# A transformer layer on eight cores: first tile of x loaded ahead, weight loads and the reload spread with it, and identity matmuls in the layer norm's gaps

## The chip, the cores and the metric

The program runs on the 8 NeuronCores of one Trainium2 chip. Cores 0 to 3 are one die, cores 4 to 7 the other. Every core does the same work on its own batch entry (2048 rows of 4096 numbers); no core talks to another. The metric is device time in microseconds (us) of the slowest core. A lower number is better.

## What is computed

Per core: a layer norm of x, then attention (32 query heads, 16 key and value heads, causal) and a quantised feed-forward product on the normed rows, and both are added to x.

```python
def _layernorm(x, axis=-1, eps=1e-5):
    m = jnp.mean(x, axis=axis, keepdims=True)
    v = jnp.var(x, axis=axis, keepdims=True)
    return (x - m) / jnp.sqrt(v + eps)
...
        q = (x @ Wq.T + bq).reshape(B, T, N_HEADS, HEAD_DIM)
        k = (x @ Wk.T + bk).reshape(B, T, N_KV_HEADS, HEAD_DIM)
        v = (x @ Wv.T + bv).reshape(B, T, N_KV_HEADS, HEAD_DIM)
        ...
        scores = jnp.einsum('bgkqd,bkld->bgkql', q, k) * SCALE
        scores = jnp.where(causal, scores, jnp.float32(-jnp.inf))
        w = jax.nn.softmax(scores, axis=-1)
        out = jnp.einsum('bgkql,bkld->bgkqd', w, v)
...
        x_scales = jnp.max(jnp.abs(xf), axis=-1, keepdims=True) / 127.0
        x_int8 = jnp.clip(jnp.round(xf / x_scales), -128, 127).astype(jnp.int8)
        y = jnp.einsum('mk,nk->mn', x_int8.reshape(-1, K), w_int8, preferred_element_type=jnp.int32).astype(jnp.float32)
        y = (y * matmul_out_scale[0]).astype(jnp.float16)
        out = y * weight_scale * x_scales_h[:, :, None]
...
    xn = _layernorm(x, axis=-1)
    x = x + _L0_attn_ref(xn, ...) + _L0_ffn_ref(xn, ...)
```

## The kernel before

**Tiles.** The 2048 rows of a core are 16 tiles (`tt` = 0 to 15) of 128 rows by 4096 columns in float32, 2 MB each. `xT` keeps the normed, transposed x of all tiles in bf16. Weights come in 64 blocks `b` (`wqkv`, 128 output columns each, in the order K, V, Q, Q of head group 0, then of group 1, and so on); a block is 2 MB of float32 in HBM that the DMA casts to 1 MB of bf16, loaded by POOL's queue in eight pieces (`load_w`) into one of the four parts of `W`. x is loaded by SP's queue (`load_x`).

**Slots.** The products are cut into slots, `pj_ps` in the trace: 256 slots of the projections, then 128 of the feed-forward, 32 matmuls of 128x512 each (the V blocks: 128 of 128x128). Each slot runs in quarters, and between them stand the scores (`s_ps`) and values (`o_ps`) of two attention items. Items alternate between a short row of keys and a long one; the probabilities of an item, `p_sm` or `p_big`, go through a DMA transpose on SP's queue to `pt_sm` or `pt_big` before PE can use them in `values`.

**The ramp.** Slots 0 to 11 run in the layer norm. For each tile: DVE takes the statistics (`stats`, eight `BATCH_NORM_STATS2`), ACT the square root, DVE two small steps (`scale_shift`), and ACT scales the tile into `xT` (`normalise`, counted by `norm_done`). PE transposes it in 32 matmuls into four banks `tr_ps`, and ACT (three banks) and DVE (one) copy them back into `xT` (`evac_x`). ACT normalises tile tt + 1 only after it has copied tile tt. PE runs slot 0 behind tile 4, slot 1 behind tile 5, slot 2 behind tile 6, none behind tile 7, slot 3 behind tile 8, and so on; slots 9 to 11 follow tile 15. Slot 0 needs weight block 0, slot 1 block 1, slot 2 block 2; block 3 is needed at slot 12.

**Buffers and waits of the ramp.** x tiles land in three buffers: `x_t0`, `x_t1`, and the last eighth of `xTf`, which is the place that tiles 14 and 15 take up in `xT`. `X_BUF` says which tile uses which; a load waits until the tile that had the buffer has been normalised. SP issues the first tile in four pieces, then tile 1, two small loads (`bqk_sb`, `mos_sb`, both counted by `const_ld`), tile 2, and then each further tile when its buffer is free. DVE waits for `const_ld` before its first statistics. POOL issues weight blocks 0 to 3 when `norm_done` is 1, 2, 4 and 7.

**The reload.** The quantised, transposed x was stored to HBM (`s_xqT`) during the attention. Around slot 256 it is loaded back over `xT`, 1 MB for each of the 16 tiles, in four pieces by POOL's queue (`load_xq`). Tiles 0 to 3 are gated by counts of `sc_done` (attention items scored; two items per slot): the first and the second item of slot 253, the second of slot 254 and the first of slot 255; every tile from 4 on is issued as a whole at the first item of slot 256 - 4 + tt. The last 24 items run beside feed-forward slots 0 to 11. In that stretch SP's queue also loads and stores the strips of the output (`xst`, `ast`, `out`), in line with the DMA transposes.

**Lines.** `load_x` is L244, `load_w` L387, `load_xq` L398, `transpose_x` L463, the statistics L659, the square root L597, the normalising L601, the copies L593 and L673, projection slots L503 and L499, feed-forward slots L511, scores L535, values L555, the DMA transposes L296, L299 and L302.

Of the kernel before, what the change touches and what calls it, by code (L numbers as in the profile page):

```python
# [11 lines left out]
AF = mybir.ActivationFunctionType  # L12
# [5 lines left out]
NT = T // 128  # L18
# [11 lines left out]
RAMP_SLOTS = 12  # L30
FFN0 = 256
# [39 lines left out]
def build_nc():  # L71
# [14 lines left out]
    with ExitStack() as es:  # L86
# [80 lines left out]
        nmr_done = semaphore("nmr")  # L167
        norm_done = semaphore("norm")
        tr_done = semaphore("tr")
        ev_act = semaphore("ev_act")  # L170
# [38 lines left out]

        X_BUF = [0, 1, 2, 0, 1, 2, 0, 1, 2, 0, 1, 2, 0, 1, 0, 1]  # L210

# [28 lines left out]
        def _(sp):  # L240
# [95 lines left out]
            for j in range(4):  # L336
                sp.dma_start(out=x_in(0)[:, j * 1024:(j + 1) * 1024],
                             in_=x[0:128, j * 1024:(j + 1) * 1024]).then_inc(x0_ld[j], 16)
            load_x(1)
            sp.dma_start(out=bqk_sb[:], in_=bqk[:]).then_inc(const_ld, 16)  # L340
            sp.dma_start(out=mos_sb[:], in_=mos_rep[:]).then_inc(const_ld, 16)
            for tt in range(2, NT):
                load_x(tt)
# [40 lines left out]
        def _(gp):  # L384
# [10 lines left out]

            def load_xq(tt):
                for i in range(4):
                    gp.dma_start(out=xT[:, tt, 8 * i:8 * i + 8, :],  # L398
                                 in_=s_xqT[tt][:, i * 1024:(i + 1) * 1024].rearrange("p (k m) -> p k m", k=8)
                                 ).then_inc(xq_ld[tt], 16)  # L400

            for b in range(4):
                gp.wait_ge(norm_done, (1, 2, 4, 7)[b])
                for j in range(8):
                    load_w(b, j)
# [18 lines left out]
            for i in range(4):  # L424
                gp.wait_ge(sc_done, 2 * (FFN0 - 4 - RAMP_SLOTS) + i + 1)
                load_sub(0, i, w_ld[0])
            for tt in range(4):
                gp.wait_ge(pj_done, slot_of(15, 3, 0) + 1)
                gp.wait_ge(sc_done, 2 * (FFN0 - 3 - RAMP_SLOTS) + (1, 2, 4, 5)[tt])
                load_xq(tt)  # L430
            gp.wait_ge(pj_done, FFN0)
            for i in range(4):
                load_sub(1, i, sub1_ld[i])
            for tt in range(4, NT):
                gp.wait_ge(pj_done, slot_of(15, 3, tt // 4) + 1)
                gp.wait_ge(sc_done, 2 * (FFN0 - 4 + tt - RAMP_SLOTS) + 1)
                load_xq(tt)
            gp.wait_ge(pv_done, N_ITEMS)
# [16 lines left out]
        def _(pe):  # L455
            def transpose_x(tt):
                for bg in range(4):
                    if tt >= 1 and bg < 3:
                        pe.wait_ge(ev_act, 3 * (tt - 1) + bg + 1)
# [100 lines left out]
            def ramp_slot(G):  # L560
# [4 lines left out]
                for qd in range(4):  # L565
                    quarter(G, qd)

            for tt in range(NT):
                pe.wait_ge(norm_done, tt + 1)
                transpose_x(tt)  # L570
                if tt >= 4 and tt % 4 < 3:
                    ramp_slot(3 * (tt // 4 - 1) + tt % 4)
# [16 lines left out]
        def _(act):  # L589
# [9 lines left out]
            def normalise(tt):  # L599
                act.wait_ge(nmr_done, tt + 1)  # L600
                act.activation(xT[:, tt, :, :].rearrange("p k m -> p (k m)"), x_in(tt), AF.Identity,  # L601
                               bias=nmr[:, tt:tt + 1], scale=rstd[:, tt:tt + 1]).then_inc(norm_done, 1)

            def quantise(h):
                t, o = quant_step(h)
# [29 lines left out]

            act.wait_ge(const_done, 1)
            sqrt_var(0)
            for tt in range(NT):
                normalise(tt)
                if tt + 1 < NT:  # L640
                    sqrt_var(tt + 1)
                evac_x(tt)
# [8 lines left out]
        def _(v):  # L651
# [114 lines left out]
            v.wait_ge(const_done, 1)  # L766
            v.wait_ge(const_ld, 32)
            stats(0)
            scale_shift(0)
            for tt in range(NT):  # L770
                if tt + 1 < NT:
                    stats(tt + 1)
                    scale_shift(tt + 1)
                evac_x(tt)
                if tt >= 5 and (tt - 1) % 4 < 3:
                    evac_slot(3 * ((tt - 1) // 4 - 1) + (tt - 1) % 4)
# [65 lines left out]
```

## Time and profile before

| | us |
|---|---|
| median of the runs | 3390.41 |
| lowest run | 3382.69 |
| the profiled execution | 3408.72 |
| its span on the slowest core, core 7 | 3407.0 |
| PE busy in that span | 3259.0 (96%) |
| DVE busy | 1836.8 (54%) |
| ACT busy | 816.3 (24%) |

The profile is of one execution, on its slowest core. The engines are PE (matmuls), PEld (PE's weight loads), DVE, ACT, POOL and SP; a name with a q behind it (SPq) is the engine's instruction queue. The page gives busy times by engine, the clock that PE was granted (1.00 is full speed, 2.4 GHz; 0.50 is 1.2 GHz), the busy share of the 16 DMA engines, and the chain of work that ended last. A share of busy time is an average over the whole run; the change touches the first 230 us and some 200 us around 2400 to 2600, so the rows below are taken from these stretches.

### The profile page before, as it was taken

The numbers are of one execution on the slowest core, as the hardware profiler recorded it, in microseconds if no ns is written. First come the engines' busy times: TensorE is split into PE (matmuls) and PEld (weight loads), VectorE is DVE, ScalarE is ACT, GpSimd is POOL, SyncE is SP. The second block draws the span as 40 slices with busy tenths as digits, with TensorE's granted clock in tenths as the row PEclk, the third lists the DMA queues.
The fourth block names the chain that finished last, engine by engine and source line by source line (L and its number), as shares of the span: only waits on it lengthen the run. The fifth ranks groups of instructions, "written<-read, shape, count | busy, mean of one in ns | idle before, by whom it ended". The sixth has DMA issues, their size and how long they took to land.

```text
span 3407.0 us, 67910 instructions; the slowest of 8 cores (3350.0 to 3407.0 us)
## 1 busy us (share of the span) xinstructions
PE 3259.0 (96%) x24576; PEld 1891.8 (56%) x24576; DVE 1836.8 (54%) x3286; ACT 816.3 (24%) x914; POOL 316.9 (9%) x604
## 2 busy tenths in 40 slices
PE   3699999999999999999999999999878999999999
PEld 3456575765656566575675756656434444444444
DVE  5435566566566566566566556655444443343443
ACT  5532332332332332332333233232211000000000
POOL 1000111111111111111111111111210000000000
PEclk8788999999999999999999999999889999999999
DMA  8545888879878978988977987988898444434433
GB/s 243 158 92 100 131 129 161 138 129 152 142 130 154 140 135 146 154 131 139 157 133 138 156 133 133 157 135 133 181 194 241 136 165 167 155 126 167 168 113 109
DMA packets 894852, 502.66 MB, mean 148 GB/s; under 512 B 677184, under 2 KB 810304, under 8 KB 891712
## 3 DMA queue, kind: packets, MB, share of 16 engines
q1 hardware_dynamic: 812368, 380.84, 51.6%
q0 software_dynamic: 82160, 117.48, 21.3%
q8 instruction: 206, 3.38, 0.4%
q14 instruction: 118, 0.97, 0.1%
HBM read 305.16 MB, written 83.89 MB: 114 GB/s over the span
## 4 chain that ended last, share of the span: by engine, by line
PE 84%; DMA 7%; SPq 4%; DVE 2%; ACT 1%; issue 1%; POOL 0%; DVEq 0%; ACTq 0%; POOLq 0%
PE pj_ps L503 36%; PE pj_ps L511 23%; PE pj_ps L499 12%; PE o_ps L555 7%; PE s_ps L535 6%; DMA pt_big<-p_big 3%; DMA W<-wqkv 1%; DMA out<-xst 1%; DVE ngm L726 1%; SPq L299 1%; SPq L296 1%; SPq L260 1%; SPq L302 1%; DVE bn L659 1%; SPq L286 1%
## 5 line engine op out<-in xcount | busy, mean ns | idle before, releaser
L503 PE MATMUL pj_ps<-xT,W 128*128 128x512 bf16 x6144 | 1415.3, 385 | 19.4 <-DMA W<-wqkv 17.7
L503 PEld LDWEIGHTS pj_ps<-xT,W 128*128 128x128 bf16 x6144 | 603.3, 99 | 730.5 <-issue 91.9
L511 PE MATMUL pj_ps<-W,xT 128*128 128x512 bf16 x4096 | 896.5, 381 | 4.9 <-DMA W<-wf 2.6
L726 DVE TENSOR_REDUCE ngm<-s_ps 128x1 f32<-128x128 f32 (+15 forms) x512 | 661.3, 1292 | 54.3 <-DVE s_ps L724 2.3
L511 PEld LDWEIGHTS pj_ps<-W,xT 128*128 128x128 bf16 x4096 | 402.6, 98 | 492.6 <-issue 17.6
L732 DVE RECIPROCAL rcp<-o_ps 128x1 f32<-128x1 f32 x512 | 86.2, 168 | 799.7 <-PE o_ps L555 799.6
L499 PE MATMUL pj_ps<-W,xT 128*128 128x128 bf16 x8192 | 485.6, 221 | 2.2 <-DMA W<-wqkv 2.2
L499 PEld LDWEIGHTS pj_ps<-W,xT 128*128 128x128 bf16 x8192 | 474.2, 99 | 15.8 <-issue 3.2
L387 POOL DMA_DIRECT2D W<-wqkv x512 | 270.4, 533 | 2110.1 <-PE s_ps L535 1393.7
L628 ACT ACTIVATE p_big<-s_ps,ngm 128x1024 bf16<-128x1024 f32 (+7 forms) x256 | 189.7, 741 | 1153.2 <-DVE ngm L726 1060.6
L535 PE MATMUL s_ps<-kT,qT 128*128 128x512 bf16 (+3 forms) x1280 | 322.7, 350 | 5.4 <-ACT p_big L628 3.8
L622 ACT ACTIVATE p_sm<-s_ps,ngm 128x128 bf16<-128x128 f32 (+7 forms) x256 | 189.7, 741 | 482.7 <-DVE ngm L726 447.4
L748 DVE TENSOR_SCALAR y<-pj_ps,mos_sb 128x512 f16<-128x512 f32 x128 | 96.0, 750 | 365.8 <-PE pj_ps L511 365.7
L633 ACT ACTIVATE p_big<-s_ps,ngm 128x1024 bf16<-128x1024 f32 x256 | 283.5, 1108 | 23.6 <-DMA pt_big<-p_big 23.4
L555 PE MATMUL o_ps<-v,pt_big 128*128 128x129 bf16 x3200 | 233.5, 222 | 45.9 <-DMA pt_big<-p_big 45.6
L555 PEld LDWEIGHTS o_ps<-v,pt_big 128*128 128x128 bf16 x3200 | 205.7, 98 | 97.6 <-issue 55.1
L738 DVE SCALAR_TENSOR_TENSOR at_st<-o_ps,rcp,bvt 128x128 f32<-128x128 f32 x512 | 179.6, 351 | 92.1 <-DVE rcp L732 91.8
L724 DVE TENSOR_TENSOR s_ps<-s_ps,cmask 128x128 f32<-128x128 f32 x512 | 150.1, 293 | 19.3 <-PE s_ps L535 12.8
L535 PEld LDWEIGHTS s_ps<-kT,qT 128*128 128x128 bf16 x1280 | 109.9, 98 | 59.7 <-issue 14.7
L750 DVE TENSOR_TENSOR xst<-xst,ast 128x512 f32<-128x512 f32 x128 | 87.5, 684 | 83.7 <-DMA ast<-s_at 83.7
L555 PE MATMUL o_ps<-v,pt_sm 128*128 128x129 bf16 x1152 | 108.5, 220 | 1.9 <-DMA pt_sm<-p_sm 1.9
L555 PEld LDWEIGHTS o_ps<-v,pt_sm 128*128 128x128 bf16 x1152 | 84.1, 98 | 46.9 <-issue 4.5
(44 smaller groups left out, 979.1 us busy)
## 6 DMA issues: line engine op xcount, KB each, us to landing
W<-wqkv POOLq DMA_DIRECT2D x512, 128.0 KB, 3.9
s_at<-at_st SPq DMA_DIRECT2D x512, 64.0 KB, 3.2
Wf<-x SPq DMA_DIRECT2D x128, 256.0 KB, 3.7
xst<-x SPq DMA_DIRECT2D x128, 256.0 KB, 2.8
ast<-s_at SPq DMA_DIRECT2D x128, 256.0 KB, 3.2
out<-xst SPq DMA_DIRECT2D x128, 256.0 KB, 2.1
W<-wf POOLq DMA_DIRECT2D x7, 4096.0 KB, 13.4
x_t<-x SPq DMA_DIRECT2D x11, 2048.0 KB, 12.6
```

What stands on the lines that cost most here:

```text
L387: gp.dma_start(out=W[:, w_slot(b), 4 * j:4 * j + 4, :], in_=wqkv[b][:, j * 512:(j + 1) * 512].rearrange("p (k m) -> p k m", k=4)).then_inc ...
L499: ins = pe.matmul(ps[:, qd * 128:(qd + 1) * 128], xT[:, 4 * tc + qd, k, :], W[:, w_slot(4 * g + kind), k, :], start=(k == 0), stop=(k == N ...
L503: ins = pe.matmul(ps[:], W[:, w_slot(4 * g + kind), k, :], xT[:, 4 * tc:4 * tc + 4, k, :], start=(k == 0), stop=(k == NK - 1))
L511: ins = pe.matmul(ps[:], xT[:, tt, k, :], wb[:, :, k, :], start=(k == 0), stop=(k == NK - 1))
L535: ins = pe.matmul(s_ps[:, base + c0:base + c0 + cw], qT[head][:, qt * 128:(qt + 1) * 128], kT[g % 2][:, c0:c0 + cw], start=True, stop=True)
L555: ins = pe.matmul(o_ps[:, 0:129], src[:, j * 128:(j + 1) * 128], vv[g % 2][:, j, 0:129], start=(j == order[0]), stop=(j == order[-1]))
L622: act.activation(p_sm[:, 0:nl], s_ps[:, 1024:1024 + nl], AF.Exp, bias=ngm[:, n % 4:n % 4 + 1]).then_inc(exB_done, 1)
L628: act.activation(p_big[:, 1024:nl], s_ps[:, 1024:nl], AF.Exp, bias=ngm[:, n % 4:n % 4 + 1]).then_inc(exB_done, 1)
L633: act.activation(p_big[:, 0:1024], s_ps[:, 0:1024], AF.Exp, bias=ngm[:, n % 4:n % 4 + 1]).then_inc(exA_done, 1)
L724: v.tensor_tensor(dg, dg, cmask[:], ALU.add).then_inc(mk_done, 1)
L726: v.reduce_max(ngm[:, n % 4:n % 4 + 1], s_ps[:, base:base + nl], AXX, negate=True).then_inc(mx_done, 1)
L738: v.scalar_tensor_tensor(at_st[n % 4][:], o_ps[:, 0:128], rcp[:, n % 2:n % 2 + 1], bvt[g % 2][:], ALU.mult, ALU.add).then_inc(o_done, 1)
```

## The change

Five edits, all in the ramp but one:

1. **x.** SP loads tile 1 only when the second piece of tile 0 has landed, and tile 2 when the fourth has; the two small loads come behind tile 2. The order of buffers is 0, 2, 1 throughout, so that tile 14 reuses the buffer of tile 11 and tile 15 that of tile 12 (before: of tiles 12 and 13). DVE waits for `const_ld` only at tile 5, no longer ahead of the first statistics.
2. **The first tile.** ACT loads its table by a square root of a constant before any data is there. Tile 0 is normalised in four pieces, and PE starts on each piece (`norm0_done`).
3. **Weights.** POOL issues blocks 0 to 3 at `norm_done` 1, 3, 5 and 9.
4. **Identity matmuls.** PE multiplies the identity by itself into the unused bank `o_ps`: 120 times at the start, and 60 times ahead of the transposes of each of tiles 1 to 4.
5. **The reload.** Pieces of tiles 0 to 3 are spread at three per item over six items; of a tile from 4 on two pieces are issued at the first item of its slot and two at the second.

```diff
-        X_BUF = [0, 1, 2, 0, 1, 2, 0, 1, 2, 0, 1, 2, 0, 1, 0, 1]
+        X_BUF = [0, 2, 1, 0, 2, 1, 0, 2, 1, 0, 2, 1, 0, 2, 1, 0]
...
+            sp.wait_ge(x0_ld[1], 16)
             load_x(1)
+            sp.wait_ge(x0_ld[3], 16)
+            load_x(2)
             sp.dma_start(out=bqk_sb[:], in_=bqk[:]).then_inc(const_ld, 16)
             sp.dma_start(out=mos_sb[:], in_=mos_rep[:]).then_inc(const_ld, 16)
-            for tt in range(2, NT):
+            for tt in range(3, NT):
                 load_x(tt)
...
-                gp.wait_ge(norm_done, (1, 2, 4, 7)[b])
+                gp.wait_ge(norm_done, (1, 3, 5, 9)[b])
...
-            for tt in range(4):
+            for i in range(16):
                 gp.wait_ge(pj_done, slot_of(15, 3, 0) + 1)
-                gp.wait_ge(sc_done, 2 * (FFN0 - 3 - RAMP_SLOTS) + (1, 2, 4, 5)[tt])
-                load_xq(tt)
+                gp.wait_ge(sc_done, 2 * (FFN0 - 3 - RAMP_SLOTS) + 1 + 3 * i // 8)
+                load_xq(i // 4, i % 4)
...
                 gp.wait_ge(pj_done, slot_of(15, 3, tt // 4) + 1)
-                gp.wait_ge(sc_done, 2 * (FFN0 - 4 + tt - RAMP_SLOTS) + 1)
-                load_xq(tt)
+                for i in range(4):
+                    gp.wait_ge(sc_done, 2 * (FFN0 - 4 + tt - RAMP_SLOTS) + 1 + i // 2)
+                    load_xq(tt, i)
...
+            def keep_busy(n):
+                for _ in range(n):
+                    pe.matmul(o_ps[:, 0:128], ident[:], ident[:], start=True, stop=True)
+
+            keep_busy(120)
             for tt in range(NT):
-                pe.wait_ge(norm_done, tt + 1)
+                if 1 <= tt < 5:
+                    keep_busy(60)
                 transpose_x(tt)
...
+            def normalise_first():
+                act.wait_ge(nmr_done, 1)
+                for bg in range(4):
+                    ins = act.activation(xT[:, 0, 8 * bg:8 * bg + 8, :].rearrange("p k m -> p (k m)"),
+                                         x_in(0)[:, bg * 1024:(bg + 1) * 1024], AF.Identity,
+                                         bias=nmr[:, 0:1], scale=rstd[:, 0:1])
+                    if bg < 3:
+                        ins.then_inc(norm0_done, 1)
+                ins.then_inc(norm_done, 1)
...
+            act.activation(amx[:, 0:1], eps_sb[:], AF.Sqrt)
             sqrt_var(0)
...
-            v.wait_ge(const_ld, 32)
             stats(0)
...
+                if tt == 5:
+                    v.wait_ge(const_ld, 32)
```

SP's queue from its first instruction, before (`x_t` and `xTf` are the buffers of x, and the semaphore in brackets is what the row waits for):

```order
L337 DMA x_t<-x 128x1024 x4
L244 DMA x_t<-x 128x4096
L340 DMA bqk_sb<-bqk 128x48
L341 DMA mos_sb<-mos_rep 128x1
L244 DMA xTf<-x 128x4096
L244 DMA x_t<-x 128x4096 [waits s_norm] x2
```

and of the change:

```order
L338 DMA x_t<-x 128x1024 x4
L245 DMA xTf<-x 128x4096 [waits s_x0_ld1]
L245 DMA x_t<-x 128x4096 [waits s_x0_ld3]
L344 DMA bqk_sb<-bqk 128x48
L345 DMA mos_sb<-mos_rep 128x1
L245 DMA x_t<-x 128x4096 [waits s_norm]
L245 DMA xTf<-x 128x4096 [waits s_norm]
```

Tiles 1 and 2 now wait for pieces of tile 0 (`s_x0_ld1`, `s_x0_ld3`), and the small loads stand behind both; nothing new stands between the tiles from 3 on.

PE from its first matmul, before (the transposes of tile 0 and the first two banks of tile 1):

```order
L463 MATMUL tr_ps<-ident,xT 128x128 [waits s_const,s_norm]
L463 MATMUL tr_ps<-ident,xT 128x128 x31
L463 MATMUL tr_ps<-ident,xT 128x128 [waits s_norm,s_ev_act]
L463 MATMUL tr_ps<-ident,xT 128x128 x7
L463 MATMUL tr_ps<-ident,xT 128x128 [waits s_ev_act]
```

and of the change:

```order
L578 MATMUL o_ps<-ident 128x128 [waits s_const]
L578 MATMUL o_ps<-ident 128x128 x119
L471 MATMUL tr_ps<-ident,xT 128x128 [waits s_norm0]
L471 MATMUL tr_ps<-ident,xT 128x128 x7
L471 MATMUL tr_ps<-ident,xT 128x128 [waits s_norm0]
L471 MATMUL tr_ps<-ident,xT 128x128 x7
L471 MATMUL tr_ps<-ident,xT 128x128 [waits s_norm0]
L471 MATMUL tr_ps<-ident,xT 128x128 x7
L471 MATMUL tr_ps<-ident,xT 128x128 [waits s_norm]
L471 MATMUL tr_ps<-ident,xT 128x128 x7
L578 MATMUL o_ps<-ident 128x128 x60
L471 MATMUL tr_ps<-ident,xT 128x128 [waits s_norm,s_ev_act]
```

The identity matmuls stand ahead of the tile that they precede and wait for nothing but the constants.

POOL's queue at the reload, before (the last pieces of part 0 of the first feed-forward weights, then tiles 0 and 1 of the reload):

```order
L393 DMA W<-wf 128x1024 [waits s_sc] x3
L398 DMA xT<-s_xqT 128x1024 [waits s_pj,s_sc]
L398 DMA xT<-s_xqT 128x1024 x3
L398 DMA xT<-s_xqT 128x1024 [waits s_pj,s_sc]
L398 DMA xT<-s_xqT 128x1024 x3
```

and of the change (tiles 0 to 3, the next part of the weights, and tile 4):

```order
L397 DMA W<-wf 128x1024 [waits s_sc] x3
L401 DMA xT<-s_xqT 128x1024 [waits s_pj,s_sc] x16
L397 DMA W<-wf 128x1024 [waits s_pj]
L397 DMA W<-wf 128x1024 x3
L401 DMA xT<-s_xqT 128x1024 [waits s_pj,s_sc]
L401 DMA xT<-s_xqT 128x1024 [waits s_sc] x3
```

The number of pieces and their order are the same; each now has a wait of its own.

## Rows read from the trace of the kernel before

**Rows 1.** Span and granted clock by die, median of four cores each.
```profile
die 0 (median of its cores): 3366.7 us, clock 0.985
die 1 (median of its cores): 3394.4 us, clock 0.975
```

**Rows 2.** Windows: us; busy PE, PEld, DVE, ACT, POOL (count); clock, DMA share, GB/s.
```profile
24.00:31.00 7.00, 0.00 (x0) 0.00 (x0) 5.02 (x12) 5.21 (x3) 0.00 (x0) 1.00 0.01 5
31.00:110.00 79.00, 38.67 (x387) 32.66 (x388) 46.12 (x91) 47.72 (x37) 17.07 (x32) 0.75 1.01 264
110.00:230.00 120.00, 106.87 (x900) 70.92 (x899) 50.92 (x96) 56.87 (x42) 8.47 (x16) 0.80 0.42 111
```

**Rows 3.** Chain, 0 to 400 us: start us, us, what.
```profile
60.18 48.79 DMA W<-wqkv
...
166.50 10.46 DMA x_t<-x
...
244.31 4.20 PE pj_ps L503 x16
...
371.04 3.45 PE pj_ps L503 x16
```

**Rows 4.** Timeline, 0 to 60 us: start, us, engine, line, what [idle before, releaser].
```profile
19.75 4.84 DVE L659 BATCH_NORM_STATS2 bn<-x_t 128x6 f32<-128x512 f32 x8 [17.86 <-DMA mos_sb<-mos_rep]
...
25.14 1.28 ACT L597 ACT_TABLE_LOAD   x1 [25.14 <-DVE mean L662]
...
27.37 3.80 ACT L601 ACTIVATE xT<-x_t,nmr,rstd 128x4096 bf16<-128x4096 f32 x1 [0.63 <-DVE nmr L668]
...
31.31 3.57 PE L463 MATMUL tr_ps<-ident,xT 128*128 128x128 bf16 x32 [31.31 <-ACT xT L601]
```

**Rows 5.** Loads of x, 0 to 2.9 us: from issue to landing.
```profile
DMA to landing us min/median/max: 4.2/7.2/9.4
```

**Rows 6.** Weight block 2: its eight issues (ns each, first, last start), landing.
```profile
L387 POOL DMA_DIRECT2D W<-wqkv x8: 532/572/604, 56.6 to 60.2; - x8
...
DMA to landing us min/median/max: 22.5/34.0/48.8
```

**Rows 7.** DMA queues, 31 to 110 us: packets, MB, share of 16 engines.
```profile
q1 hardware_dynamic: 1151, 16.78, 59.3%
q0 software_dynamic: 4397, 4.01, 41.6%
```

**Rows 8.** Timeline of PE, 64 to 120 us.
```profile
76.64 1.95 PE L463 MATMUL tr_ps<-ident,xT 128*128 128x128 bf16 x32
...
109.11 9.84 PE L503 MATMUL pj_ps<-xT,W 128*128 128x512 bf16 x32 [17.68 <-DMA W<-wqkv]
```

**Rows 9.** Windows of core 3 (die 0), 200 to 300 us.
```profile
200.00:300.00 100.00, 99.18 (x828) 60.23 (x826) 54.54 (x98) 26.16 (x31) 7.74 (x15) 1.00 0.67 109
```

**Rows 10.** Windows of core 7 (die 1), 200 to 300 us.
```profile
200.00:300.00 100.00, 98.28 (x568) 50.65 (x567) 35.05 (x63) 20.06 (x23) 8.47 (x16) 0.81 0.46 75
```

**Rows 11.** Chain, 2405 to 2450 us.
```profile
2413.61 16.44 DMA pt_big<-p_big
```

**Rows 12.** PE's waits, 2400 to 2610 us: line waited for: total us, times, longest.
```profile
PE o_ps L555 <- DMA pt_big<-p_big: 41.6, 18, 8.2
```

**Rows 13.** Timeline of POOL, 2499 to 2516 us: the reload.
```profile
2500.36 2.12 POOL L398 DMA_DIRECT2D xT<-s_xqT  x4 [9.46 <-PE s_ps L535]
```

**Rows 14.** Timeline of SP's queue, 2499 to 2516 us.
```profile
2501.07 1.23 SPq L299 DMA_TRANSPOSE pt_big<-p_big  x1
2502.39 3.86 SPq L302 DMA_TRANSPOSE pt_big<-p_big  x1
...
2514.09 1.21 SPq L299 DMA_TRANSPOSE pt_big<-p_big  x1
```

**Rows 15.** DMA queues, 2440 to 2600 us: packets, MB, share of 16 engines.
```profile
q1 hardware_dynamic: 36512, 17.98, 55.6%
q0 software_dynamic: 4416, 13.63, 36.7%
```

More of the change, by code:

```diff
@@ L168, in build_nc @@
         norm_done = semaphore("norm")
+        norm0_done = semaphore("norm0")
         tr_done = semaphore("tr")
@@ L394, in load_sub, with load_xq @@
                              in_=src[:, j, 8 * i:8 * i + 8, :]).then_inc(sem, 16)
[L396 to L400, printed above, removed]
+            def load_xq(tt, i):
+                gp.dma_start(out=xT[:, tt, 8 * i:8 * i + 8, :],
+                             in_=s_xqT[tt][:, i * 1024:(i + 1) * 1024].rearrange("p (k m) -> p k m", k=8)
+                             ).then_inc(xq_ld[tt], 16)
             for b in range(4):
-                gp.wait_ge(norm_done, (1, 2, 4, 7)[b])
+                gp.wait_ge(norm_done, (1, 3, 5, 9)[b])
                 for j in range(8):
@@ L457, in transpose_x @@
                 for bg in range(4):
+                    if tt == 0 and bg < 3:
+                        pe.wait_ge(norm0_done, bg + 1)
+                    elif bg == 3 or tt >= 1 and bg == 0:
+                        pe.wait_ge(norm_done, tt + 1)
                     if tt >= 1 and bg < 3:
@@ L636, in _ @@
             act.wait_ge(const_done, 1)
+            act.activation(amx[:, 0:1], eps_sb[:], AF.Sqrt)
             sqrt_var(0)
             for tt in range(NT):
-                normalise(tt)
+                if tt == 0:
+                    normalise_first()
+                else:
+                    normalise(tt)
                 if tt + 1 < NT:
```

## The prediction, made blind

> **What bounds the kernel now.** I read the page first: PE is busy for 3259.0 of 3407.0 us, so a change that takes no matmul away can only win where PE stands still or is slow. The spans by core come next: die 1 is 28 us longer than die 0, at a lower mean clock [rows 1], so the time is set by a core of die 1. Then the windows of the ramp. From 24 to 31 us the DMA engines move next to nothing (share 0.01), from 31 to 110 us they are full (1.01), and from 110 to 230 us PE is busy for 107 of 120 us [rows 2]. So the ramp has three parts: a start that waits, a stretch bound by DMA, and a stretch bound by PE. The chain says what joins the last two: PE's slot 2 starts at 109.11 us after 17.68 us of idleness, released by weight block 2 [rows 8], whose last piece takes 48.8 us from issue to landing [rows 3, 6]. Everything behind slot 2 is PE in order, so what slot 2 gains, the end gains.
>
> The hole at 24 to 31 us comes from the first tile. DVE starts its statistics at 19.75 us, released by the small load `mos_sb` and not by x [rows 4]; the tile is normalised by 27.37 + 3.80 = 31.2 us [rows 4], and only that lets tile 3 and weight block 0 be issued. Tiles 1 and 2 have landed by then, and nothing is in flight.
>
> **The first tile.** Its four pieces are issued by 2.4 us and the slowest lands after 9.4 us at most [rows 5], at 11.8 us. The last two statistics are 2 of 8 in 4.84 us, 1.2 us: 13.0. From the end of the statistics (24.6) to the scaling (27.37) pass 2.8 us, of which 1.28 us are the table load [rows 4] that now lies ahead of the data: 1.5 us remain, 14.5. Four pieces of together 3.8 us: 18.3 us instead of 31.2. Tile 2 lands around 25 us as now, so tile 3 and block 0 are in flight behind it and the hole of 7 us closes. What the wait of tile 1 for a piece of tile 0 costs lies behind the bytes of tile 0, which go first on the same queue today.
>
> **Block 2 and slot 2.** From 31 to 110 us x takes 59.3% of the engines for 8 tiles, 0.593 x 79 / 8 = 5.9 us a tile, and the weights 41.6% for 4 blocks, 8.2 us a block [rows 7]. Until 109 us tiles 3 to 10 and blocks 0 to 2 are done: 8 x 5.9 + 3 x 8.2 = 71.5 us; the remaining 6.5 us of these 78 belong to block 3. The later gates of blocks 1 and 2 cost nothing while their queue still works on the block ahead, which a latency of 48.8 us for a block that takes 8.2 us says it does. Block 3 now waits for tile 8, which stands behind slot 2, so its 6.5 us leave the stretch. Slot 2 then starts between 109 - 7 = 102 us (only the hole closes) and 95.5 us (block 3's share goes too). Between the ends I take 99, a gain of **10 us**, because the 16 engines do not finish evenly. Slots 0 and 1 and the transposes are ready before: PE waits 17.68 us now.
>
> The DMA row says that a weight block beside x gets far less than its size asks for: in 79 us the queue q0 moved 4.01 MB in 4397 packets, q1 16.78 MB in 1151 [rows 7]. The Trainium skill (DMA: Bandwidth & Descriptors, "SWDGE vs HWDGE vs iDMA") says that within a DMA engine the two kinds of queue are served in turn; by that rule blocks issued 13 us sooner draw their turns 13 us sooner, and slot 2 would start at 96 us, near the lower end. The trace has blocks and tiles interleaved, which agrees, but cannot show the turns.
>
> **Behind slot 2.** 120 us follow until slot 12, as now. Tile 14's load is the last releaser there, 10.46 us from the end of tile 12's scaling [rows 3]; with the new buffer order it starts a tile sooner. PE idles 13 us in the whole stretch [rows 2] and most of it is the wait for tiles 8 and 12 to be scaled, which stays. I take **1 us**.
>
> **Identity matmuls.** 32 transposes of the same size take 3.57 us at the low clock [rows 4] and 1.95 us at full [rows 8], 0.11 and 0.06 us each. 120 of them end between 9 and 15.3 us, before the first scaled piece at 15.5 us. 60 take 3.7 to 6.7 us, with the transposes 5.6 to 10.3 us, against a tile each 9 us or so (5.9 us of x and part of a block): at the worst 1 us late per tile, covered by the wait for block 2. Warm transposes save up to 1.6 us per tile, covered by the same. Without that cover (block 2 early) they would win up to 4 x 1.6 = 6 us or lose up to 4 us. I take **0**.
>
> **The reload.** In 2440 to 2600 us a slot takes 13.0 us (the transposes of two long items are issued at 2501.07 and 2514.09 [rows 14]), and PE waits 41.6 us in total for `pt_big` [rows 12]. A tile's four pieces are issued at 2500.36 us, just ahead of the transposes [rows 13, 14]. But the engines are full: 55.6 + 36.7 = 92.3% [rows 15]. Another order can win 7.7% of 160 us, 12 us, and the bytes stay. The two delayed pieces come at the second item, some 4 us later, still inside the 9 us in which the transposes are under way. At worst they are in the way of the short item too: half a tile of the reload is 0.367 x 160 / 13 / 2 = 2.2 us, times 12 slots 27 us. Near neither end, I take 0 for the steady slots. The burst ahead of them, with a wait of 16.44 us for one transpose [rows 11], has eight pieces at once now and six then two later: 2 x 1.1 us and a little, **3 us**.
>
> **Sum.** -10 - 1 - 0 - 3 = -14 us. Against the profiled execution, 3408.7 us, that is 3394.7; the median of the runs shown, 3390.4, lies 18.3 us below the profiled one, so the forecast is **3376.4 us**.
>
> **Rivals.**
> - *Block 2 no earlier.* Tiles are also issued 13 us sooner, keep the engines full, and block 2, behind a later gate, lands at 109 us. For it: blocks are starved beside x [rows 6, 7]. Against it: only three buffers exist and the total work until then is 71.5 us. Only 4 us remain: 3386.
> - *More.* Block 2 at 95.5 us (3.5 us more), the early tiles warm (2 us), and the reload's order worth its 12 us: 3376 - 16 = 3360. For it: the 16.44 us stall [rows 11] is more than the mean transpose costs. Against it: full engines.
> - *Slower: the granted clock.* Core 7 runs at 0.81 from 200 to 300 us, core 3 at 1.00 [rows 9, 10], and half a slot takes 4.20 us against 3.45 [rows 3]: 18% of each us. The identity matmuls set all 8 cores to work at once at 2 us, and the ramp's matmuls are closer together. If that makes the 0.81 stretch of the slowest die longer by 150 us, it costs 27 us: 3403. It decides from 14 / 0.18 = 78 us on. Against it: the identity matmuls end where PE idles anyway, and cores of die 0 did the same ramp at 1.00. The Trainium skill (TensorE: Matmul & The Clock Gate, "Part 1: The HAM clock gate (the "warmup" mystery)") has a limiter that takes a whole die to 13/16 once three of its cores run dense matmuls, and holds it while the load lasts. By that rule both dies would be at 0.81 throughout, with half slots of 4.20 us; the trace agrees in the number, and not in that it holds: the same core's half slot is 3.45 us at 371 us [rows 3].
> - *Slower at the reload.* The second pieces delay the short items by half their bound: +13 us, 3390, no change.
>
> **Chances.** The forecast 0.45 (its own range 3368 to 3384), block 2 no earlier 0.20, more 0.15, clock 0.12, reload 0.08. The range 3358 to 3402 takes in the bounds of the ramp (6.5 us) and of the reload, and leaves out part of "more" and of the clock. A change of 2%, 68 us, is about the least that a measurement of this kernel can tell from none. No sum of the ramp reaches it: PE needs 107 us of its last 120 and the DMA 71.5 of its 78. Faster by over 2%: 0.02; slower by over 2%, which takes a stretch at 0.81 some 450 us longer: 0.03; within 2%: 0.95.
>
> **What would show it.** The DMA share from 24 to 31 us near 1; tile 0 scaled by 18 us; block 2 landed and slot 2 started at 95 to 102 us, slot 12 about 11 us sooner than at 229; the waits for `pt_big` from 2400 to 2600 us near 40 us in total. Wrong if slot 2 starts at 105 us or later, if the waits for `pt_big` change by more than 12 us, or if the 0.81 stretch of the slowest die is longer by 80 us.

## The result, and the profile after

| | before | changed |
|---|---|---|
| median, us | 3383.38 | 3368.21 |
| lowest, us | 3376.82 | 3362.87 |
| profiled execution, span of the slowest core, us | 3407.0 | 3372.8 |

The ratio is 0.9954, with a 95% interval of 0.9939 to 0.9968: the change saves some 15 us, under half a per cent, clear of noise and far inside 2%. (Disturbed executions, in which one die runs much longer at a low clock, are left out of the ratios.)

The first windows of the changed kernel, core 2, have the columns of [rows 2]: us; busy time of PE, PEld, DVE, ACT, POOL; clock; DMA share; GB/s.

```profile
24.00:31.00 7.00, 0.82 (x9) 0.85 (x10) 5.95 (x12) 6.22 (x5) 0.00 (x0) 0.78 1.04 293
31.00:89.00 58.00, 41.22 (x526) 35.79 (x524) 33.95 (x67) 37.54 (x29) 8.47 (x16) 0.85 1.00 266
89.00:194.00 105.00, 91.65 (x898) 63.12 (x899) 54.76 (x105) 60.20 (x44) 12.70 (x24) 0.93 0.55 152
```

The hole is gone: from 24 to 31 us the DMA engines are full (1.04) where they stood at 0.01. The stretch that they bound ends at 89 us, and the one that PE bounds takes 105 us where core 7 took 120. The timeline of the same core shows the start, against [rows 4]:

```profile
1.97 1.28 ACT L661 ACT_TABLE_LOAD   x1 [1.97 <-DVE ident L793]
2.04 9.45 PE L578 MATMUL o_ps<-ident 128*128 128x128 bf16 x120 [2.04 <-DVE ident L793]
...
10.86 1.29 DVE L687 BATCH_NORM_STATS2 bn<-x_t 128x6 f32<-128x512 f32 x2 [0.24 <-DMA x_t<-x]
...
13.65 4.63 ACT L621 ACTIVATE xT<-x_t,nmr,rstd 128x1024 bf16<-128x1024 f32 x4 [0.63 <-DVE nmr L696]
...
18.35 0.33 SPq L245 DMA_DIRECT2D x_t<-x  x1
...
18.91 4.37 POOL L391 DMA_DIRECT2D W<-wqkv  x8 [17.60 <-ACT xT L621]
...
30.18 3.57 PE L471 MATMUL tr_ps<-ident,xT 128*128 128x128 bf16 x32 [6.52 <-ACT xT L615]
```

Tile 0 is scaled at 18.3 us; tile 3 and weight block 0 go out at once (31.3 us before). Weight block 2 and the slots that wait for weights, against [rows 6, 8]:

```profile
L391 POOL DMA_DIRECT2D W<-wqkv x8: 532/571/604, 56.6 to 60.3; - x8
...
DMA to landing us min/median/max: 13.5/20.4/28.9
```

```profile
76.09 8.77 PE L507 MATMUL pj_ps<-W,xT 128*128 128x128 bf16 x128 [6.32 <-DMA W<-wqkv]
...
89.32 8.75 PE L511 MATMUL pj_ps<-xT,W 128*128 128x512 bf16 x32 [2.68 <-DMA W<-wqkv]
```

Block 2 is issued at the same time as before, 56.6 us, and lands 28.9 us after its last issue instead of 48.8: the block ahead of it was out sooner. PE's idleness ahead of slot 2 falls from 17.7 to 2.7 us.

At the reload these rows show no gain. PE's waits from 2360 to 2570 us, and the chain's two transposes ahead of slot 256:

```profile
PE o_ps L563 <- DMA pt_big<-p_big: 46.9, 15, 7.0
```

```profile
2368.41 16.07 DMA pt_big<-p_big
2398.05 17.10 DMA pt_big<-p_big
```

That is 46.9 us against 41.6 [rows 12], in as long a stretch, and stalls of 16 and 17 us where one of 16.4 us stood [rows 11].

One profile of either kernel is one execution, and the first one of the kernel before had die 1 at 0.81 in the ramp. So the experiments below are read by four marks, each the mean over the eight cores of what their timelines show: the start of slot 2, of slot 12 (the first `s_ps` matmul), the time between them, and the time from the evacuation of slot 252 to that of feed-forward slot 12. Ratios are to the kernel before, timed on the same chip, and go by the slowest core. The last column goes by all cores at full clock: it takes the dies on which each of the four cores has a mean granted clock of 0.982 or more, and gives their mean span in the kernel before minus that in this kernel, in us, both on the same chip, with a 95% interval.

| kernel | slot 2 | slot 12 | 2 to 12 | slot 252 to f.-f. 12 | ratio [95%] | mean span gained |
|---|---|---|---|---|---|---|
| before, second profile | 103.6 | 212.6 | 109.0 | 199.1 | 0.9987 [0.9970, 1.0003] | 1.6 ± 1.9 |
| changed | 92.6 | 196.2 | 103.6 | 198.8 | 0.9954 [0.9939, 0.9968] | (not recorded) |
| changed, again | 94.0 | 197.6 | 103.6 | 199.2 | 0.9940 [0.9923, 0.9957] | 17.7 ± 2.0 |
| changed, no identity matmuls | 92.8 | 196.7 | 103.9 | 196.7 | 0.9927 [0.9907, 0.9947] | 20.0 ± 2.5 |
| changed, old reload | 92.8 | 196.7 | 103.9 | 204.7 | 0.9954 [0.9933, 0.9975] | 12.4 ± 2.2 |
| before, new reload alone | 103.3 | 212.6 | 109.3 | 200.9 | 0.9991 [0.9976, 1.0005] | 4.6 ± 2.4 |
| before, small loads' wait moved | 96.0 | 204.5 | 108.5 | 203.5 | 0.9980 [0.9955, 1.0005] | 9.4 ± 2.4 |
| changed, old buffers | 93.3 | 199.6 | 106.3 | 199.2 | 0.9950 [0.9931, 0.9968] | 16.4 ± 2.0 |
| changed, small loads' wait put back | 107.7 | (0.81) | | | 0.9966 [0.9935, 0.9997] | -1.1 ± 3.5 |
| changed, old gates | 95.4 | (0.81) | | | 0.9944 [0.9915, 0.9972] | 12.7 ± 2.9 |
| changed, tile 8 held | 86.3 | 192.7 | 106.4 | 201.6 | 0.9920 [0.9902, 0.9937] | 23.8 ± 2.0 |
| no identity, tile 8 held | 82.3 | (0.81) | | | 0.9896 [0.9850, 0.9942] | 24.5 ± 3.6 |
| no identity, tiles 7 and 8 held | 79.4 | 189.8 | 110.4 | 195.3 | 0.9868 [0.9837, 0.9898] | 25.2 ± 3.4 |

In the three rows marked (0.81) some cores ran at that clock behind slot 2, so no mean is given.

Four kernels were timed on one chip on which the kernel before itself ran at a lowered clock more often than they did: the wait put back, the old gates, and the two without identity matmuls in which tiles are held. In the executions that their ratios use, 90 of 152 cores of the kernel before had a mean clock under 0.982, and at least one in every execution; of these four kernels 12 of 40, 34 of 56, 2 of 16 and 4 of 40. So their ratios hold some of the clock, in their favour, and for them the last column is the one to read.

### The profile page after: what moved, and what is told of

It is laid out like the page before. It is cut to its first block, busy times and chain, and to the rows that moved or that the text cites. A ratio compares the mean times of both kernels' runs of the same rounds, so it can differ in the third digit from the quotient of the medians.

```text
span 3372.8 us, 68460 instructions; the slowest of 8 cores (3337.4 to 3372.8 us)
## 1 busy us (share of the span) xinstructions
PE 3237.7 (96%) x24682; PEld 1898.2 (56%) x24936; DVE 1837.1 (54%) x3286; ACT 817.5 (24%) x918; POOL 317.1 (9%) x604
## 4 chain that ended last, share of the span: by engine, by line
PE 81%; DMA 8%; SPq 7%; DVE 2%; issue 1%; ACT 1%; POOL 0%; DVEq 0%; ACTq 0%; POOLq 0%
PE pj_ps L511 34%; PE pj_ps L519 24%; PE pj_ps L507 11%; PE o_ps L563 6%; PE s_ps L543 6%; DMA pt_big<-p_big 4%; SPq L300 2%; DMA out<-xst 1%; SPq L261 1%; DVE ngm L754 1%; SPq L303 1%; SPq L297 1%; SPq L287 1%; DMA W<-wqkv 1%; DMA xTf<-x 1%
## 5 line engine op out<-in xcount | busy, mean ns | idle before, releaser
L511 PE MATMUL pj_ps<-xT,W 128*128 128x512 bf16 x6144 | 1392.7, 380 | 4.6 <-DMA W<-wqkv 2.7
L646 ACT ACTIVATE p_sm<-s_ps,ngm 128x128 bf16<-128x128 f32 (+7 forms) x256 | 189.6, 740 | 481.2 <-DVE ngm L754 425.1
L543 PE MATMUL s_ps<-kT,qT 128*128 128x512 bf16 (+3 forms) x1026 | 263.7, 341 | 19.5 <-ACT p_big L652 4.7
L543 PEld LDWEIGHTS s_ps<-kT,qT 128*128 128x128 bf16 x1280 | 109.6, 97 | 60.1 <-issue 12.7
```

What stands on the lines that cost most here:

```text
L511: ins = pe.matmul(ps[:], W[:, w_slot(4 * g + kind), k, :], xT[:, 4 * tc:4 * tc + 4, k, :], start=(k == 0), stop=(k == NK - 1))
L543: ins = pe.matmul(s_ps[:, base + c0:base + c0 + cw], qT[head][:, qt * 128:(qt + 1) * 128], kT[g % 2][:, c0:c0 + cw], start=True, stop=True)
L646: act.activation(p_sm[:, 0:nl], s_ps[:, 1024:1024 + nl], AF.Exp, bias=ngm[:, n % 4:n % 4 + 1]).then_inc(exB_done, 1)
```

## The experiments

**The kernel before, once more.** No edit.

> The kernel before once more, for a second profile. In the first one the cores of die 1 ran at 0.81 for some 190 us each and reached slot 12 at 228 to 229 us, those of die 0 at 209 to 214. Theory: the 0.81 stretch belongs to that execution; here no core shows it, all cores reach slot 12 at 209 to 215 us, and the time is a ratio of 1.000. Rival: the kernel before draws the 0.81 stretch by its own order of work and shows it again, and the change takes it away: then a part of the gain of 15 us is the clock.

No core shows 0.81. The span of the slowest core is 3377.5 us, 29.5 us less than in the first profile, and all cores reach slot 12 at 208 to 218 us. Core 0:

```profile
104.39 7.07 PE L503 MATMUL pj_ps<-xT,W 128*128 128x512 bf16 x32 [2.49 <-DMA W<-wqkv]
```

```profile
209.25 0.22 PE L535 MATMUL s_ps<-kT,qT 128*128 128x128 bf16 x1
```

The 0.81 stretch belonged to that execution, not to the kernel. The fair comparison is this profile with the two of the changed kernel: slot 2 sooner by 9.6 to 11.0 us, slot 12 by 15.0 to 16.4, and from slot 252 on no difference (199.1 against 198.8 and 199.2). The ramp's gain is the whole gain or nearly so: the mean span gained, 17.7 us, leaves some 2 us for the rest.

**The changed kernel, once more.** No edit.

> The changed kernel once more, beside the next three on one chip. The kernel without identity matmuls measured 3362.5 us and the changed one 3368.2, on different days of the chip, with slot 12 at 196.7 and 196.2 us on the mean of the cores. Theory (the identity matmuls are worth nothing): the changed kernel comes out at a ratio to the kernel before within 0.002 of 0.9927 here too. Rival (they cost time outside the ramp): 0.995 or above, and the profile shows where.

The ratio, 0.9940, is within the 0.002 of 0.9927 that the theory allowed, but it lies between the two ratios that it was to tell apart (0.9927 and 0.9954), and its interval overlaps both. The marks are within 1.4 us of the first profile's.

**No identity matmuls.**

```diff
-            keep_busy(120)
             for tt in range(NT):
-                if 1 <= tt < 5:
-                    keep_busy(60)
                 transpose_x(tt)
```

> The changed kernel without its identity matmuls (neither the 120 nor the 60 ahead of tiles 1 to 4). Theory: the ramp's gain is the earlier landing of weight block 2, which the DMA engines set, so nothing moves: 3368 us, within 4 us of the changed kernel; slot 2 still starts at 89 to 97 us and slot 12 at 192 to 200 us; only the transposes of the early tiles take 3.6 us instead of 2 us. Rival 1: the warm clock carries part of the gain (8 us or more): 3376 us or longer, slot 12 at 204 us or later. Rival 2: the identity matmuls change how long a die runs at 0.81; then dies at 0.81 come back here, and the time is 3380 us or more.

What they do, and what they don't, stands in two timelines. Without them (core 0), the transposes of tiles 1 to 4 run at 1.2 GHz (granted clock 0.50, tile 2's 0.57):

```profile
32.47 3.57 PE L471 MATMUL tr_ps<-ident,xT 128*128 128x128 bf16 x32 [12.54 <-ACT xT L612]
40.36 3.25 PE L471 MATMUL tr_ps<-ident,xT 128*128 128x128 bf16 x32 [4.32 <-ACT xT L612]
49.12 3.57 PE L471 MATMUL tr_ps<-ident,xT 128*128 128x128 bf16 x32 [5.52 <-ACT xT L612]
58.59 3.57 PE L471 MATMUL tr_ps<-ident,xT 128*128 128x128 bf16 x32 [5.89 <-ACT xT L612]
```

With them tile 2 takes 1.95 us at clock 1.00, and tile 1 still 3.57 at 0.50, behind 6.52 us in which PE stood still (the row of 30.18 us above). Slot 2 and slot 12 are where they were, within 1 us. No core of either kernel shows a long 0.81 stretch. The theory holds for the ramp: behind the wait for block 2 the identity matmuls are worth nothing. The time, 3362.5 us, lies 1.5 us under the range that the theory gave. The kernel without them is nominally the faster, 0.9927 against 0.9954 and 0.9940, and 20.0 us of mean span against 17.7, but the marks of the ramp show no place for it and the intervals overlap; whether they cost a microsecond or more stays open.

**The old reload in the changed kernel.** POOL's waits as before, each tile's four pieces together.

```diff
-            for i in range(16):
+            for tt in range(4):
                 gp.wait_ge(pj_done, slot_of(15, 3, 0) + 1)
-                gp.wait_ge(sc_done, 2 * (FFN0 - 3 - RAMP_SLOTS) + 1 + 3 * i // 8)
-                load_xq(i // 4, i % 4)
+                gp.wait_ge(sc_done, 2 * (FFN0 - 3 - RAMP_SLOTS) + (1, 2, 4, 5)[tt])
+                for i in range(4):
+                    load_xq(tt, i)
...
+                gp.wait_ge(sc_done, 2 * (FFN0 - 4 + tt - RAMP_SLOTS) + 1)
                 for i in range(4):
-                    gp.wait_ge(sc_done, 2 * (FFN0 - 4 + tt - RAMP_SLOTS) + 1 + i // 2)
                     load_xq(tt, i)
```

> The changed kernel with the reload of before (tiles 0 to 3 whole, each later tile whole at the first item of its slot). Theory after the first profile: the spread reload is worth nothing, since the engines are full there: 3368 us, within 4 us, and the stretch from slot 252 to feed-forward slot 12 takes 195 to 201 us on the mean of the cores, as in both kernels. Rival, the prediction's term: 3 us lost, 3371. Rival 2: the spread reload costs time and the ramp gained more than the total shows: 3362 or less.

**The new reload in the kernel before.** The same edit the other way round.

> The kernel before with the new reload alone. Three profiles with the new reload have 198.8, 196.7 and 201.6 us from slot 252 to feed-forward slot 12 on the mean of the cores, three with the old one 197.6, 204.7 and 203.5. The prediction's term: 3 us gained, a ratio of 0.999. Theory from the first profile: nothing, 1.000. Rival: 7 us or more gained, 0.998 or below, as the two timed kernels with and without it suggest (3373.7 against 3362.5 and 3358.1).

The first has the stretch from slot 252 on at 204.7 us, outside the 195 to 201 that was expected and 6 us longer than the changed kernel, and yet the same ratio, 0.9954. The second has it at 200.9, 2 us longer than the kernel before without it, and a ratio of 0.9991. Over all profiles the stretch is 197.6 (first profile), 199.1, 204.7 and 203.5 us with the old reload, and 198.8, 199.2, 196.7, 199.2, 201.6 and 200.9 with the new, in the four kernels named under the table 195.3 to 197.8: 201.2 and 198.1 on the mean, 3 us apart, where one kind alone scatters by 6 or 7 us. By the slowest core the isolated edit, 0.9991 with an interval to 1.0005, can't be told from zero, and it is just what the prediction's 3 us would give. The mean spans can tell it: the new reload alone gains 4.6 us (2.2 to 7.0), 4.1 with the second timing of the kernel before taken in, and the changed kernel loses some 5 us by the old one (12.4 against 17.7, on different chips). So the reload is probably worth 3 to 5 us; no profile shows the place of it. The rival of 7 us or more is at the edge of both intervals.

**The wait for the small loads, moved alone, in the kernel before.**

```diff
             v.wait_ge(const_done, 1)
-            v.wait_ge(const_ld, 32)
             stats(0)
...
                 evac_x(tt)
+                if tt == 5:
+                    v.wait_ge(const_ld, 32)
```

> The kernel before, with one edit: DVE waits for the two small loads at tile 5 and not ahead of the first statistics. Theory: the first tile is scaled some 9 us sooner (x lands at 12 us, not 19.7), table load still in the path, so at about 20 us; tile 3 and weight block 0 are issued then, the DMA hole of 7 us at 24 to 31 us closes, and slot 2 starts about 7 us sooner: 3376 us against 3383, slot 12 at 203 to 208 us on cores at full clock. Rival: the gain needs the weights' later gates, this alone does nothing: 3383 us.

The timeline of core 3, and its window of the old hole:

```profile
13.60 1.28 ACT L597 ACT_TABLE_LOAD   x1 [13.60 <-DVE mean L662]
...
15.82 3.80 ACT L601 ACTIVATE xT<-x_t,nmr,rstd 128x4096 bf16<-128x4096 f32 x1 [0.63 <-DVE nmr L668]
...
20.25 4.36 POOL L387 DMA_DIRECT2D W<-wqkv  x8 [18.94 <-ACT xT L601]
```

```profile
24.00:31.00 7.00, 0.00 (x0) 0.00 (x0) 6.25 (x13) 6.26 (x5) 0.61 (x2) 0.67 0.99 284
```

The hole is closed (0.99), slot 2 is 7.6 us sooner, slot 12 8.1 us, and the mean span 9.4 us shorter: half of the gain comes from taking one wait out of the first tile's way. Tile 0 is scaled at 20.1 us on the mean of the cores, and at 19.1 and 19.2 in the changed kernel's profiles. So the table load ahead of the data, the four pieces and the new order of the loads, none of which was run alone, bring tile 0 only 1 us forward between them.

**The same wait put back into the changed kernel.** `v.wait_ge(const_ld, 32)` stands ahead of `stats(0)` again, all else as changed.

> The changed kernel with DVE's wait for the two small loads back ahead of the first statistics. These loads now stand behind tile 2 on SP's queue and landed at 24 to 31 us, so tile 0 is scaled at 36 us or so, later than the 31.5 us before. Theory: the hole in the DMA comes back, 8 us and more, slot 2 starts 10 us or more later, at 103 us or more, slot 12 at 208 us or more, 3380 us. Rival: the gain came from the order of x and the gates, and this changes little: slot 12 under 200 us.

```profile
26.73 4.84 DVE L687 BATCH_NORM_STATS2 bn<-x_t 128x6 f32<-128x512 f32 x8 [24.84 <-DMA mos_sb<-mos_rep]
```

The statistics of tile 0 wait until 26.7 us (core 2), because the small loads now stand behind tile 2; slot 2 starts at 107.7 us, 14 us later than in the changed kernel and 4 later than before. By the mean spans the whole gain is gone (-1.1 us, -4.6 to 2.4); the ratio of 0.9966 is one of those that the clock flatters. The order of the loads and the place of the wait belong together.

**The old gates.** `(1, 3, 5, 9)` back to `(1, 2, 4, 7)`.

> The changed kernel with POOL's gates for weight blocks 0 to 3 as before (1, 2, 4, 7). Theory: the queue is still busy with the block ahead when the later gates open, so blocks 0 to 2 do not move, but block 3 is issued before slot 2 and shares the engines with block 2: slot 2 2 to 4 us later than the 93.3 us of the changed kernel, slot 12 at 199 to 201 us against 196.9, 3371 us. Rival: the gates are worth nothing, 196 to 198. Rival 2: the gates hold block 2 back and without them it is sooner, slot 12 at 194 or less.

Block 2 is issued sooner and lands later, at 94.8 us on the mean of the cores instead of 91.5, block 3 at 101.6 instead of 135; slot 2 starts at 95.4, 2 us later than the changed kernel's 93.3. On the two cores without a 0.81 stretch slot 2 to slot 12 takes 102.8 and 103.0 us, as in the changed kernel. Blocks 1 and 2 are issued 8 and 9 us sooner by these gates and land no sooner, so it is block 3, issued at 77 us instead of 108, that takes a share that block 2 needs, 2 us of it. The three gates were moved in one run; that it is block 3's is read from the landings.

**The old buffers.** `X_BUF` as before.

> The changed kernel with the buffers of x as before (0, 1, 2 in turn, and 0, 1, 0, 1 for tiles 12 to 15), so that tiles 14 and 15 are loaded a tile later. The prediction's term: 1 us lost; slot 2 to slot 12 takes 104.6 us on the mean of the cores instead of 103.6. Rival: the stretch behind slot 2 was 106.4 us on die 0 before and 108.5 in the kernel with the one wait moved, so the buffer order carries 3 to 5 us: 107 us or more.

Slot 2 to slot 12 takes 106.3 us instead of 103.6: the buffer order is worth 2.7 us. What it removes is the wait for tile 14. In the second profile of the kernel before, core 4, slot 7 (L499) ends at 172.3 us and tile 14's transposes (the L463 row) start at 177.06:

```profile
165.01 7.31 PE L499 MATMUL pj_ps<-W,xT 128*128 128x128 bf16 x128
177.06 3.27 PE L463 MATMUL tr_ps<-ident,xT 128*128 128x128 bf16 x32 [4.74 <-ACT xT L601]
```

and on core 6 DVE waits 5.1 us for the tile itself:

```profile
DVE bn L659 <- DMA x_t<-x: 5.1, 1, 5.1
```

In the changed kernel, core 2, the transposes follow slot 7 at once:

```profile
153.09 7.31 PE L507 MATMUL pj_ps<-W,xT 128*128 128x128 bf16 x128
160.24 1.95 PE L471 MATMUL tr_ps<-ident,xT 128*128 128x128 bf16 x32
```

On the mean of the cores the gap ahead of tile 14 is 2.6 us before, 1.0 with the old buffers in the changed kernel, and none in the changed kernel.

**Holding x tiles back for the weights.** If work on the DMA engines ahead of a weight block sets its slot, a tile that is not needed yet is in its way.

```diff
             for tt in range(3, NT):
+                if tt == 8:
+                    sp.wait_ge(w_ld[2], 128)
                 load_x(tt)
```

> The changed kernel, and SP does not issue x tile 8 (and what is behind it) until weight block 2 has landed. If DMA work ahead of block 2 sets slot 2, two tiles of 5.9 us leave it: block 2 lands at about 80 us instead of 89 to 94, slot 2 then starts behind slot 1 (block 1 lands at 76 to 86, slot 1 takes 9, transposes 2) at 86 to 95 us: a gain of 2 to 4 us, 3365 us. Rival: tiles 8 to 10 then come late and the scaling of tile 8 (before: from 101 us) waits for them: slot 12 at 200 us or later, 3372 us or more.

Block 2 lands at 80.6 us instead of 91.5, and slot 2 starts behind slot 1 without a wait for weights (core 6; its next two x loads go out at 80.74 us, when block 2 has landed):

```profile
74.00 8.93 PE L509 MATMUL pj_ps<-W,xT 128*128 128x128 bf16 x128 [4.04 <-DMA W<-wqkv]
...
80.74 0.81 SPq L245 DMA_DIRECT2D x_t<-x  x2
...
82.78 1.95 PE L473 MATMUL tr_ps<-ident,xT 128*128 128x128 bf16 x32
84.56 7.07 PE L513 MATMUL pj_ps<-xT,W 128*128 128x512 bf16 x32
...
104.49 3.57 PE L473 MATMUL tr_ps<-ident,xT 128*128 128x128 bf16 x32 [11.07 <-ACT xT L617]
```

The loads that make way are those of tiles 8 and 9. Tile 10 was behind block 2 already: in the changed kernel its load goes out only after block 2 has landed, on every core (core 0, where slot 2 starts at 90.86 us):

```profile
95.77 0.33 SPq L245 DMA_DIRECT2D xTf<-x  x1
```

Two tiles at 5.9 us are 11.8 us, and block 2 lands 10.9 us sooner. Slot 2 gains 7 us, slot 12 only 4: the wait ahead of tile 8's transposes grows from 5.5 us, on every core of the changed kernel, to 11.07 on this core and 7.9 on the mean of the eight.

**The same without identity matmuls.**

> The changed kernel without identity matmuls, and x tile 8 held until weight block 2 has landed. Theory: both add up, and the identity matmuls are worth nothing: slot 12 at 192 to 194 us as in the kernel with the tile held alone (192.7), 3358 us, ratio 0.992. Rival: the two single results, 0.9927 and 0.992 against 0.994 to 0.9954, add up: 0.990 or below.

The ratio is 0.9896 with an interval of 0.9850 to 0.9942, too wide to tell 0.992 from 0.990, and in its profile cores 0 and 1 run at 0.81 until 490 us. The mean span gained, 24.5 us, is that of the kernel with the identity matmuls, 23.8, within the intervals. The marks show a difference all the same: slot 1 starts at 72.4 us instead of 75.1, slot 2 at 82.3 instead of 86.3, and the six cores that are at full clock until then reach slot 12 at 189.6 us on the mean instead of 192.7. With the wait for block 2 gone, the identity matmuls may cost some 3 us of the ramp. One profile of each is thin ground for it.

**Tile 7 held for block 1 as well, without identity matmuls.**

```diff
             for tt in range(3, NT):
+                if 7 <= tt < 9:
+                    sp.wait_ge(w_ld[tt - 6], 128)
                 load_x(tt)
```

> As the kernel before this one, and x tile 7 is held until weight block 1 has landed. Theory (work on the DMA engines ahead of a block sets its slot): block 1 lands at 70 us instead of 75, slot 1 starts at 70 to 71 instead of 75, slot 2 at 82 instead of 86, slot 12 at 188 to 190, 3354 us, ratio 0.991. Rival: tiles 8 to 10 come late and the scaling of tile 8, from 98 us with tile 8 held, does not move: slot 12 at 192 to 194, no gain over holding tile 8 alone.

Core 5:

```profile
71.67 7.31 PE L509 MATMUL pj_ps<-W,xT 128*128 128x128 bf16 x128
...
80.96 7.07 PE L513 MATMUL pj_ps<-xT,W 128*128 128x512 bf16 x32 [0.20 <-DMA W<-wqkv]
...
104.00 3.57 PE L473 MATMUL tr_ps<-ident,xT 128*128 128x128 bf16 x32 [8.51 <-ACT xT L614]
```

Block 1 lands at 65.5 us on the mean (72.3 in the kernel before this one, 75.0 with tile 8 held beside the identity matmuls), slot 1 starts at 70.2 without waiting, slot 2 at 79.4, slot 12 at 189.8: 6 to 8 us sooner than the changed kernel. But against the kernel that differs by this edit alone, only block 1 and slots 1 and 2 moved (slot 2 by 2.9 us); block 2 lands at 78.1 us as at 77.9, and slot 12 is at 189.8 as at 189.6. So the expectation's rival holds: held on top of tile 8, tile 7 gains nothing at slot 12. The ratio of 0.9868 (0.9837 to 0.9898), the lowest of all, is flattered by the clock; the mean span gained is 25.2 us, not to be told from the 23.8 and 24.5 of the two kernels that hold tile 8 alone, and 7.5 us more than the changed kernel's 17.7. Holding tile 8 is what improves on the change. Slot 2 to slot 12 has grown to 110.4 us: of the 13 to 15 us gained at slot 2, 6 to 8 reach slot 12, and most of the rest goes to tiles 7 and 8, which now are late: PE waits 3.2 and 7.5 us for them on the mean, where the changed kernel waits 0 and 5.5. The next bound of the ramp is the scaling of tile 8.

## Why the prediction was right, and where it was not

The forecast was 3376.4 us, 14 us under the median shown then. Against the medians of eight runs the change saves 15 us; the time, 3368.2, lies 8 us under the forecast, 7 of which are the kernel before, whose median came down from 3390.4 to 3383.4 with more runs. The likeliest case is the one that came, but one term of its sum was mis-sized: with the 5.4 us measured behind slot 2 in place of 1, the sum is 18 us and not 14, and the mean span did shorten by 17.7 us. That the medians of the first comparison show 15 makes the forecast look closer than its terms are, which is luck.

- **The first tile: right.** Predicted scaled at 18.3 us, measured 18.3 us on core 2 and 19.2 on the mean. On core 2 two misses cancel: the scaling starts at 13.65 us instead of 14.5, and its four pieces take 4.63 us instead of 3.8. That the wait for the small loads made the hole is shown by the one edit that closes it.
- **Slot 2, 10 us: right.** 9.6 to 11.0 us by the second profile of before. That the 16 engines don't finish evenly, the reason for taking the middle, no run shows. Its parts hold as well: the hole is worth 7.6 (predicted 7), block 3's share 2 (predicted 3 of at most 6.5). That the later gates of blocks 1 and 2 cost nothing holds: with the old gates block 1 lands at 81.2 us, within 1.3 us of the changed kernel's 81.0 and 82.4. One part of the sum came otherwise: of its eight tiles ahead of block 2, tile 10 no longer is there in the changed kernel.
- **The rule of the Trainium skill on queues** (DMA: Bandwidth & Descriptors, "SWDGE vs HWDGE vs iDMA": within a DMA engine the two kinds of queue are served in turn) gave 96 us for slot 2, a gain of 13 us, where the forecast took 99, a gain of 10. Both were counted from core 7's 109 us, 3 us later than the mean of its own profile and 5 later than that of the second one, so they are compared as gains: 9.6 to 11.0 us were measured, and the rule's step came out 2 to 3 us too large. The runs that hold tiles back don't decide on the turns either: block 2 landed 10.9 us sooner with two tiles of 5.9 us out of the way, which is their whole work, in turns or not.
- **Behind slot 2, "I take 1 us": wrong in size, 5.4 us measured.** The step read the stretch on core 7, which ran at 0.81. There PE is slower and slot 7 covers nearly all of the wait for tile 14 (0.57 us are left on core 7, none or 1.2 on the others of its die). At full clock the wait is 2.6 us on the mean and 5 on single cores, and the buffer order gives back 2.7. Of the rest some 1 us is slot 2 itself: it took 8.3 us on the mean before and takes 7.1 to 7.3 now, with less idleness of PE ahead of it. The remaining 1 to 2 us were not taken apart.
- **Identity matmuls, 0: right** within what the marks can tell. The cover that the prediction named, the wait for block 2, is there. It said too that without this cover they could win or lose; in the two kernels with tile 8 held, the one without them is 3 to 4 us sooner at slots 2 and 12, on the losing side.
- **The reload, 3 us: not refuted, its place not shown.** By the slowest core the new reload can't be told from none (0.9991, 0.9976 to 1.0005); by the mean spans it is worth 4.6 us (2.2 to 7.0) alone and some 5 us inside the change. The size fits the term. The step named the stall ahead of slot 256 as the place, and there the profiles show no gain: stalls of 16 and 17 us after the change as of 16.4 before. The waits for `pt_big`, 46.9 us against 41.6, changed by less than the 12 us that would have made it wrong. The engines stay full, at 92.3% before [rows 15] and 59.3 + 37.4 = 96.7% in the like stretch after, 2400 to 2560 us.
- **The clock rival** did not come about. In the changed kernel's two profiles all cores have a granted clock of 1.00 from 200 to 2000 us, and the kernel before showed 0.81 in one of two profiles.
- **The rival "More" is added up wrongly.** 3.5 + 2 + 12 us are 17.5, not 16, and 14.5 if the 3 us of the reload that the forecast counts already are taken off: 3359 or 3362 us instead of 3360. It changes nothing else.

## What to carry to other kernels

Look at what the first tile waits for before looking at the tile: one wait for a 0.5 KB load kept the DMA engines empty for 7 us, and that hole moved everything behind it. In a stretch that the DMA engines bound, the order of what is in flight is the lever: a tile fetched ahead of its need delays a weight block that PE is about to wait for, until the tile held back is itself the late one. When a term of a few us is smaller than the scatter of the slowest core, compare the mean span of all cores at full clock, on the same chip. And read a step's slack on a core at full clock: on a slowed core PE covers waits that the others pay.

## What the runs showed of the hardware

The granted clock of 0.81 came and went by execution, mostly for 150 to 200 us at a time (on two cores of one profile until 490 us), while the same slots went on, and not always by die. Where it hit only a part of a die, the part was mostly one pair of neighbours: in the 174 executions on record a die had some but not all of its cores under a mean clock of 0.982 43 times, and in 39 of these it was cores 0 and 1, 2 and 3, 4 and 5, or 6 and 7. In the changed kernel with the wait put back, one execution had cores 2 and 3 of die 0 at it while cores 0 and 1 were not, and cores 6 and 7 of die 1 while 4 and 5 were not. The windows of cores 1, 2, 5 and 7, each in turn, from 200 to 300 us (the clock is the third number from the end):

```profile
200.00:300.00 100.00, 99.18 (x831) 60.31 (x828) 52.53 (x93) 24.14 (x29) 10.72 (x21) 1.00 0.65 111
```

```profile
200.00:300.00 100.00, 100.00 (x554) 50.47 (x553) 35.19 (x65) 18.68 (x22) 8.47 (x16) 0.80 0.43 76
```

```profile
200.00:300.00 100.00, 99.17 (x828) 60.22 (x826) 53.20 (x93) 25.95 (x31) 8.84 (x17) 1.00 0.67 112
```

```profile
200.00:300.00 100.00, 100.00 (x561) 50.66 (x560) 36.20 (x65) 18.70 (x22) 8.47 (x16) 0.82 0.44 76
```

In these 100 us a slowed core issues about 560 matmuls where the others issue 830. The Trainium skill (TensorE: Matmul & The Clock Gate, "Part 1: The HAM clock gate (the "warmup" mystery)") has this limiter act on a whole die and hold while the load lasts. The level agrees, 13/16; neither the whole die nor the holding does in these executions. What starts and ends a stretch, no run here shows.
